# Flamingo block with routed experts on one core: results of 12 of 23 expert blocks summed into token order by one-hot products, expert offsets read by one register load, first products of 15 blocks from split operands

## The chip, the cores and the metric

The kernel runs on one NeuronCore of a Trainium2 chip. The time is the device time of one launch in microseconds (us), the median of three runs. The engines are TensorE (PE; its weight loads are shown as PEld), VectorE (DVE), ScalarE (ACT), GpSimd (POOL) and SyncE (SP); SP, ACT and POOL also issue DMAs.

## The reference, cut to what matters

```python
# x [2,512,128]; ctx_1024 [2,77,128]; w12 [8,512,128]; w3 [8,128,256]; gate_w [8,128]
def xattn(q_in, k_v):                    # one head, 128 wide
    q, k, v = q_in @ Wq + bq, k_v @ Wk + bk, k_v @ Wv + bv
    return softmax(einsum('bid,bjd->bij', q, k) * 128 ** -0.5) @ v
def ffn(x):
    scores = einsum('btd,ed->bte', x, gate_w)
    topk_scores, topk_idx = top_k(scores, 2)
    probs = softmax(topk_scores)
    h12 = einsum('btd,ehd->bteh', x, w12)          # per expert
    hidden = silu(h12[..., :256]) * h12[..., 256:]
    expert_out = einsum('bteh,edh->bted', hidden, w3)
    return sum over the two chosen experts of probs * expert_out
x = x + tanh(g_xattn[0]) * xattn(layernorm(x), ctx_1024)
x = x + tanh(g_ffn[0]) * ffn(layernorm(x))
```

All data is float32. There are 1024 tokens and two experts for each, so 2048 choices.

## The kernel before, in words

Every engine has one hand-written program; the order of its instructions is the order of the code, and engines meet at semaphores. A semaphore of the kernel's own, `s_chain`, makes VectorE wait for its own earlier results where one instruction reads what the last one wrote (`chain`, `note`, `all_noted`).

The work has four stages.

1. **Attention and choice.** The 1024 tokens lie in 8 tiles of 128 (4 for each of the two batches). VectorE takes the scores (`sims`), ScalarE the exponentials (`exps`), TensorE the products (`attend`). For two tiles at a time `choose(k)` finds each token's two best experts; `residuals(k)` makes the first residual sum x2; `second_stats`, `variances` and POOL's `power` give its norm, and `normalise` (VectorE, L434) writes the normed rows `x2_n`.
2. **Sorting the choices.** `rank` on TensorE and `ranks`, `block_starts` and `slots` on VectorE give each of the 2048 choices a place in one of 23 blocks of 128 rows. A block belongs to one expert, and some places stay empty. `slot_hot` (L454) are 16 one-hot matrices; their products with `blk_hot` (L696) give `row_at`, the token row of every place. The normed rows go to DRAM (`rows_scr`, L205). POOL then issues 23 indirect DMAs, one for each block, which gather its 128 rows into `xs` (L261).
3. **The block loop.** TensorE first reads the 23 expert offsets from `expert_at` into registers (L701). Block q then takes: a transpose of `xs` (`x_transpose`, L710), a copy of it by ScalarE to `xs_col` (L332), the first product of 512 columns with the expert's weights (`up`, L716), Silu by ScalarE (L338), the multiplication by VectorE (`hidden`, L546), two transposes (L724), a copy by ScalarE (L344), the second product (`down`, L734) and a copy to `y` by VectorE (L550). In TensorE's program the parts of four blocks alternate: transpose of block q+1, `up(q)`, `hidden_transposes(q-1)`, `down(q-2)`.
4. **Back to tokens.** After its 23 gathers, POOL issues one indirect DMA for each block, which writes the block's rows to the places of their choices in `done_scr` in DRAM (L267). SP waits for all 23, reads them back in token order as `ys` (L208), and VectorE weights both results of a token by its probabilities and adds them to x2 (L567, L571); four DMAs write the output.

Between the stages `keep_warm(n)` gives TensorE n products of 512 columns of float16 zeros (L578), whose results nobody reads.

Of the kernel before, what the change touches and what calls it, by code (L numbers as in the profile page):

```python
# [4 lines left out]
F32 = mybir.dt.float32  # L5
F16 = mybir.dt.float16
I32 = mybir.dt.int32
U32 = mybir.dt.uint32
ALU = mybir.AluOpType
# [29 lines left out]
COLS_B = C_BV + DX  # L39
# [4 lines left out]
def build(nc, x, params_a, params_q, params_b, weights, out, rows_scr, done_scr):  # L44
# [7 lines left out]
    with ExitStack() as ctx:  # L52
# [12 lines left out]
        w_all = sb("w_all", [P, E, WCOL])  # L65
        x_in = sb("x_in", [P, TILES, D])
        ident = sb("ident", [P, P])
        ones_f = sb("ones_f", [P, E])
# [5 lines left out]
        zero_row = sb("zero_row", [P, D])  # L74
        minus_half = sb("minus_half", [P, T])
        table_load = sb("table_load", [P, T])
        number = sb("number", [P, 2, 2, E])
        place = sb("place", [P, P])
# [23 lines left out]
        e_scale = sb("e_scale", [P, TILES])  # L102
        e_col = sb("e_col", [J, QUARTERS, 2 * P])
        x2 = sb("x2", [P, TILES, D])
        x2_n = sb("x2_n", [P, TILES, D])
# [28 lines left out]
        p12 = sb("p12", [P, TILES, 2])  # L134
        xs = sb("xs", [P, BLOCKS, D])
        xs_col = sb("xs_col", [P, 2, P])
        silu = sb("silu", [P, 2, HID])
        hid = sb("hid", [P, 2, HID])
        hid_col = sb("hid_col", [P, 2, HID])
        y = sb("y", [P, BLOCKS, D])  # L140
        ys = sb("ys", [P, CHOICES, D])
        y_one = sb("y_one", [P, TILES, D])
# [12 lines left out]
        ps_h, ps_xs, ps_hid, ps_y = K[0:2], K[2:4], K[4:6], K[6:8]  # L155
# [7 lines left out]
        s_zero_row, s_rows = sem("zero_row_written"), [sem("rows_written0"), sem("rows_written1")]  # L163
# [5 lines left out]
        s_const, s_zeros, s_gates, s_half = sem("pool_consts"), sem("zeros_ready"), sem("gates_ready"), sem("half_gates")  # L169
        s_kps, s_k, s_wq = sem("k_psum"), sem("k_ready"), sem("wq_centred_ready")  # L170
# [11 lines left out]
        s_xn = sem("x2_normed_ready")  # L182
        s_gap, s_tanh = sem("score_gap_ready"), sem("gap_tanh_ready")
        s_xst, s_xsc = sem("block_x_psum"), sem("block_x_ready")
        s_h, s_silu, s_hid = sem("h_psum"), sem("silu_ready"), sem("hidden_ready")
        s_hidt, s_hidc = sem("hidden_transposed_psum"), sem("hidden_columns_ready")
        s_yps, s_y = sem("y_psum"), sem("y_ready")
# [5 lines left out]
        def _(sp):  # L193
# [78 lines left out]
        def _(act):  # L272
# [74 lines left out]
            for q in range(BLOCKS):  # L347
# [6 lines left out]
                if q >= 1:  # L354
                    hidden_columns(q - 1)
# [432 lines left out]
```

## Time and profile before

| What | Value |
|---|---|
| Runs | 107.31, 107.94 and 108.12 us, median 107.94 us |
| Profiled execution | 107.5 us, of which the span of the profile is 105.8 us |
| Busy share of the span | PE 63%, POOL 49%, DVE 45%, PEld 39%, ACT 30% |
| Mean granted TensorE clock | 0.777 of full |

The span begins with the first instruction and ends with the last; 1.7 us of the execution lie around it. A granted clock of 1.0 is 2.4 GHz, one of 0.5 is 1.2 GHz. POOL's busy time is the issue of indirect DMAs. The program's own waits are not busy time.

### The profile page before, as it was taken

To read this page: it belongs to the slowest core of one execution; us is meant where nothing else is said; L and a number is where in the kernel's file an instruction comes from. 1 tells how busy PE (TensorE), PEld (TensorE's weight loads), DVE (VectorE), ACT (ScalarE), POOL (GpSimd) and SP (SyncE) were. 2 spreads that over 40 slices of the span, in tenths; PEclk is the share of its full clock that TensorE was granted. 3 is DMA by queue.
4 is the path that set the end of the run, shared out by engine and by line. 5 is a ranking of instruction groups with operands and counts; after the bars stand their busy time and mean duration, and the time that the engine had idled before them with its cause. 6 is when DMAs were issued, how large, how long until landed. Compare 5 with 4: busy or idle time off the path is not lost.

```text
span 105.8 us, 1482 instructions
## 1 busy us (share of the span) xinstructions
PE 67.0 (63%) x352; PEld 41.3 (39%) x352; DVE 48.0 (45%) x224; ACT 31.5 (30%) x106; POOL 51.7 (49%) x70
## 2 busy tenths in 40 slices
PE   5997889840279800002999999999999999400000
PEld 2496663310133200001446676766766766300000
DVE  1488999998999000000032453424424334200491
ACT  3377870000000000000245565655656644100000
POOL 6462003030000377777777777777777777740000
PEclk9999976996555555555559999999999999955555
DMA  2779930002001112112133213311111111113722
GB/s 57 275 239 409 423 128 0 0 0 99 0 0 44 55 48 51 50 50 50 50 50 65 65 57 36 65 50 50 50 56 50 65 59 50 50 50 102 294 99 99
DMA packets 3929, 9.22 MB, mean 87 GB/s; under 512 B 1009, under 2 KB 1906, under 8 KB 3922
## 3 DMA queue, kind: packets, MB, share of 16 engines
q1 hardware_dynamic: 2162, 5.83, 15.0%
q0 software_dynamic: 1472, 3.02, 10.5%
q10 hardware_dynamic: 288, 0.29, 0.9%
q8 instruction: 3, 0.05, 0.2%
q14 instruction: 4, 0.03, 0.1%
HBM read 6.58 MB, written 2.56 MB: 86 GB/s over the span
## 4 chain that ended last, share of the span: by engine, by line
PE 41%; DVE 25%; DMA 14%; issue 13%; POOL 2%; SPq 1%; ACT 1%; POOLq 0%; DVEq 0%
PE bank L716 21%; PE bank L734 9%; PE bank L724 5%; DVE slot_hot L454 4%; DMA ys<-done_scr 4%; DMA x_in<-x 3%; PE bank L710 3%; DMA xs<-rows_scr,row_at 3%; DMA done_scr<-y,done_at 2%; DVE y_one L567 2%; DVE x_n L434 2%; DVE x L428 2%; DMA rows_scr<-x_n 2%; POOL done_scr L267 2%; PE bank L589 2%
## 5 line engine op out<-in xcount | busy, mean ns | idle before, releaser
L261 POOL DMA_INDIRECT xs<-rows_scr,row_at x23 | 22.0, 955 | 19.0 <-DMA rows_scr<-x_n 12.3
L546 DVE TENSOR_TENSOR hid<-silu,bank 128x256 f32<-128x256 f32 x23 | 9.7, 421 | 40.6 <-ACT silu L338 40.6
L716 PE MATMUL bank<-w_all,xs_col 128*128 x46 | 25.7, 642 | 0.2 <-ACT xs_col L332 0.2
L267 POOL DMA_INDIRECT done_scr<-y,done_at x23 | 22.3, 970 | 7.0 <-issue 5.2
L332 ACT ACTIVATE xs_col<-bank 128x128 f32<-128x128 f32 x23 | 6.3, 277 | 36.6 <-PE bank L710 34.5
L710 PE MATMUL bank<-ident,xs 128*128 128x128 f32 x23 | 6.7, 300 | 12.9 <-issue 12.9
L734 PE MATMUL bank<-w_all,hid_col 128*128 x92 | 14.2, 278 | 0.7 <-ACT hid_col L344 0.7
L338 ACT ACTIVATE silu<-bank 128x256 f32<-128x256 f32 x23 | 8.8, 384 | 16.0 <-PE bank L716 16.0
L578 PE MATMUL bank<-zeros_h 128*128 128x512 f16 x34 | 12.6, 527 | 1.2 <-DVE zeros_h L374 1.2
L734 PEld LDWEIGHTS bank<-w_all,hid_col 128*128 128x128 f32 x92 | 12.1, 192 | 1.1 <-issue 1.1
L246 POOL TENSOR_TENSOR rstd<-var_eps,minus_half 128x4 f32<-128x4 f32 x4 | 4.1, 1032 | 15.4 <-DVE var_eps L392 15.4
L724 PEld LDWEIGHTS bank<-ident,hid 128*128 128x128 f32 x46 | 6.6, 144 | 12.3 <-issue 6.6
L710 PEld LDWEIGHTS bank<-ident,xs 128*128 128x128 f32 x23 | 3.5, 156 | 14.3 <-issue 14.3
L344 ACT ACTIVATE hid_col<-bank 128x256 f32<-128x256 f32 x23 | 8.7, 378 | 1.1 <-PE bank L724 1.1
L724 PE MATMUL bank<-ident,hid 128*128 128x128 f32 x46 | 9.0, 279 | 0.0
L716 PEld LDWEIGHTS bank<-w_all,xs_col 128*128 128x128 f32 x46 | 7.6, 209 | 1.3 <-issue 1.3
L696 PE MATMUL bank<-blk_hot,slot_hot 128*128 128x23 f16 x16 | 3.2, 200 | 7.0 <-DVE slot_hot L454 6.3
L550 DVE COPY y<-bank 128x128 f32<-128x128 f32 x23 | 6.5, 284 | 1.7 <-PE bank L734 1.7
L578 PEld LDWEIGHTS bank<-zeros_h 128*128 128x128 f16 x34 | 3.8, 124 | 6.0 <-issue 3.9
L567 DVE SCALAR_TENSOR_TENSOR y_one<-ys,p,x 128x128 f32<-128x128 f32 x8 | 2.3, 344 | 7.3 <-DMA ys<-done_scr 7.3
L696 PEld LDWEIGHTS bank<-blk_hot,slot_hot 128*128 128x128 f16 x16 | 1.7, 104 | 8.9 <-DVE blk_hot L467 6.7
L454 DVE TENSOR_SCALAR slot_hot<-place,slot,token_no 128x128 f16<-128x128 f32 x16 | 4.2, 337 | 0.0
(108 smaller groups left out, 71.0 us busy)
## 6 DMA issues: line engine op xcount, KB each, us to landing
w_all<-weights SPq DMA_DIRECT2D x4, 768.0 KB, 6.7
ys<-done_scr SPq DMA_DIRECT2D x2, 512.0 KB, 4.3
x_in<-x SPq DMA_DIRECT2D x2, 256.0 KB, 3.4
rows_scr<-x_n SPq DMA_DIRECT2D x2, 256.0 KB, 2.0
out<-y_out SPq DMA_DIRECT2D x4, 128.0 KB, 1.7
xs<-rows_scr,row_at POOLq DMA_INDIRECT x23, 2.7
done_scr<-y,done_at POOLq DMA_INDIRECT x23, 2.2
par_a<-params_a ACTq DMA_DIRECT2D x1, 142.0 KB, 3.3
```

Of the source, the lines that this page charges most:

```text
L261: pool.indirect_dma_start(out=xs[:, q], out_offset=None, in_=rows_scr, in_offset=bass.IndirectOffsetOnAxis(ap=row_at[:, q:q + 1], axis=0)) ...
L267: pool.indirect_dma_start(out=done_scr, in_=y[:, q], in_offset=None, out_offset=bass.IndirectOffsetOnAxis(ap=done_at[:, q:q + 1], axis=0)) ...
L338: act.activation(silu[:, q % 2], ps_h[q % 2][:, 0:HID], ACT.Silu).then_inc(s_silu, 1)
L344: act.activation(hid_col[:, q % 2], ps_hid[q % 2][:, 0:HID], ACT.Copy).then_inc(s_hidc, 1)
L454: dve.tensor_scalar(slot_hot[:, g], place[:], slot[:, g:g + 1], token_no[:, g:g + 1], ALU.is_equal, ALU.mult).then_inc(s_slot, 1)
L546: dve.tensor_tensor(hid[:, q % 2], silu[:, q % 2], ps_h[q % 2][:, HID:2 * HID], ALU.mult).then_inc(s_hid, 1)
L550: dve.tensor_copy(y[:, q], ps_y[q % 2][:, 0:D]).then_inc(s_y, 1)
L578: pe.matmul(bank_[:], zeros_h[:, 0:P], zeros_h[:], start=True, stop=True)
L710: pe.transpose(ps_xs[q % 2][:, 0:P], xs[:, q], ident[:]).then_inc(s_xst, 1)
L716: pe.matmul(ps_h[q % 2][:], xs_col[:, q % 2], w_flat[:, bass.ds(at[q], 2 * HID)], start=True, stop=True).then_inc(s_h, 1)
L724: last = pe.transpose(pair(ps_hid[q % 2], j, P), pair(hid[:, q % 2], j, P), ident[:])
L734: last = pe.matmul(ps_y[q % 2][:, 0:D], pair(hid_col[:, q % 2], j, P), w_flat[:, bass.ds(at[q] + (2 * HID + j * D), D)], start=j == 0, sto ...
```

## The change

- **Results to tokens.** Only blocks 0 to 10 (`SCATTERED = 11`) still go to DRAM by indirect DMA, and SP reads them back as soon as these are written. Their DRAM rows are cleared beforehand from a tile of zeros (POOL fills `ys`, SP writes it to `done_scr`). For blocks 11 to 22 VectorE makes a one-hot matrix `whose` of 128 x 1024 (slot against token), and TensorE multiplies the block's result by it and adds into two PSUM banks (`to_tokens`), which hold the sum over blocks for all tokens. The result is split into `y_hi` and `y_lo` of type float32r, so this takes four products of 512 columns for each block. At the end ScalarE copies the two banks, TensorE transposes them in 8 pieces, and VectorE adds them to `base`, the sum of `ys` and x2.
- **Probabilities** travel with the gathered rows: `x2_n` and `rows_scr` have 130 columns instead of 128. VectorE works out `p_slot` for each block with two instructions on one column, and ScalarE multiplies by it while it copies the result (`results`, now on ScalarE). The tanh of the score gap moves ahead of the loop.
- **Split operands.** From block 8 on `up` is three float32r products (hi·hi, hi·lo, lo·hi) of 512 columns instead of one float32 product. ScalarE makes `w_hi` of all experts ahead of the loop (8 copies of 128 x 512); VectorE makes `w_lo` of expert q in iteration q of the loop, and `xs_lo` for each block from 8 on.
- **One register load.** The 23 offsets are read by one instruction.
- **Choices by batch.** `choose` and `residuals` treat four tiles in place of two, `ranks` both batches in one pass; the gate's tanh is put into `v_ext` (now made by ScalarE) instead of into `e_scale`. The bias of v is added by a product of one row.
- **Norm on ScalarE.** VectorE makes `shift_n`; ScalarE writes `x2_n`. `place` and with it the input of the `slot_hot` instructions is float16 now. `row_numbers` stands ahead of `block_experts`.
- **Banks.** Transposed x, transposed hidden and result of a block share one of four PSUM banks; banks 6 and 7 take the sums.
- `keep_warm` has 6, 12 and 10 passes in place of 2, 4, 4, 8 and 10.

```diff
+SCATTERED = 11
+SPLIT_FROM = 8
+ROW = D + 2
...
+            sp.wait_ge(s_clear, 1)
+            sp.dma_start(choice_rows, ys[:]).then_inc(s_cleared, 16)
             for b in range(B):
                 sp.wait_ge(s_xn, T * (b + 1))
+                sp.wait_ge(s_p, 2 * (b + 1))
                 sp.dma_start(token_rows[:, b * T:(b + 1) * T], x2_n[:, b * T:(b + 1) * T]).then_inc(s_rows[b], 16)
-            sp.wait_ge(s_done, 16 * BLOCKS)
+            sp.wait_ge(s_cleared, 16)
+            sp.wait_ge(s_done, 16 * SCATTERED)
...
+            pool.iota(token_col[:], pattern=[[1, TILES], [TILES, P]], base=1, channel_multiplier=0,
+                      allow_small_or_imprecise_dtypes=True).then_inc(s_const, 1)
+            pool.memset(ys[:], 0.0).then_inc(s_clear, 1)
...
-            for q in range(BLOCKS):
+            for q in range(SCATTERED):
                 pool.wait_ge(s_y, q + 1)
...
+            def w_high(e):
+                act.wait_ge(s_w[e // 2], 16)
+                act.activation(w_hi[:, e, 0:2 * HID], w_all[:, e, 0:2 * HID], ACT.Copy).then_inc(s_whi, 1)
+
+            def normalise(b):
+                act.wait_ge(s_shift, b + 1)
+                for t in range(b * T, (b + 1) * T):
+                    act.activation(x2_n[:, t, 0:D], x2[:, t], ACT.Identity, bias=shift_n[:, t:t + 1],
+                                   scale=rstd[:, TILES + t:TILES + t + 1]).then_inc(s_xn, 1)
...
+            def results(q):
+                act.wait_ge(s_yps, q + 1)
+                act.wait_ge(s_ps, q + 1)
+                if q >= SCATTERED + 2:
+                    act.wait_ge(s_acc, q - SCATTERED - 1)
+                act.activation(y[:, q] if q < SCATTERED else y_hi[:, q % 2], ps_y(q), ACT.Copy,
+                               scale=p_slot[:, q:q + 1]).then_inc(s_y, 1)
...
             for q in range(BLOCKS):
+                if q + 1 < BLOCKS and q + 1 >= SPLIT_FROM:
+                    x_low(q + 1)
                 hidden(q)
...
+                block_probabilities(q)
+                if q < E and SPLIT_FROM < BLOCKS:
+                    w_low(q)
+                if q - 1 >= SCATTERED:
+                    whose_rows(q - 1)
+                if q - 2 >= SCATTERED:
+                    results_low(q - 2)
+            results_low(BLOCKS - 2)
+            whose_rows(BLOCKS - 1)
+            results_low(BLOCKS - 1)
...
+            def whose_rows(q):
+
+                if q >= SCATTERED + 2:
+                    dve.wait_ge(s_acc, q - SCATTERED - 1)
+                dve.tensor_scalar(whose[:, q % 2], token_col[:], row_f[:, q:q + 1], None, ALU.is_equal).then_inc(s_whose, 1)
...
-            at = [pe.value_load(expert_at[0:1, q:q + 1], min_val=0, max_val=(E - 1) * WCOL) for q in range(BLOCKS)]
+            _, at = nc.values_load_multi_w_load_instructions(expert_at[0:1, 0:BLOCKS], engines=[mybir.EngineType.PE],
...
+                    pe.wait_ge(s_wlo, E)
+                    pe.matmul(ps_h[q % 2][:], xs_hi[:, q % 2], w_hi_flat[:, here], start=True, stop=False)
+                    pe.matmul(ps_h[q % 2][:], xs_hi[:, q % 2], w_lo_flat[:, here], start=False, stop=False)
+                    pe.wait_ge(s_xlo, q - SPLIT_FROM + 1)
+                    pe.matmul(ps_h[q % 2][:], xs_lo[:, q % 2], w_hi_flat[:, here], start=False, stop=True).then_inc(s_h, 1)
...
+                for b in range(B):
+                    of = whose[:, q % 2, b * T:(b + 1) * T].rearrange("p t n -> p (t n)")
+                    pe.matmul(ps_acc[b][:], y_hi[:, q % 2], of, start=q == SCATTERED, stop=False, skip_group_check=True)
+                    last = pe.matmul(ps_acc[b][:], y_lo[:, q % 2], of, start=False, stop=q == BLOCKS - 1,
+                                     skip_group_check=True)
```

What stands in a row on TensorE between the last products of the sorting stage and the first block, before; the ISA rows check the register's value and work on it, and load and ISA rows come 23 times:

```order
L578 MATMUL bank<-zeros_h 128x512 x8
L696 MATMUL bank<-blk_hot,slot_hot 128x23 x16
L578 MATMUL bank<-zeros_h 128x512 x10
L701 TENSOR_LOAD expert_at
L701 ISA x2
...
L710 MATMUL bank<-ident,xs 128x128 x2
L716 ISA
```

And at the same place now:

```order
L705 MATMUL bank<-zeros_h 128x512 x12
L818 MATMUL bank<-blk_hot,slot_hot 128x23 x16
L705 MATMUL bank<-zeros_h 128x512 x10
L823 TENSOR_LOAD expert_at
L838 MATMUL bank<-ident,xs 128x128 x2
L846 ISA
```

One load is left of 23, and none of the rows between.

TensorE late in the loop, one block before, with the bank numbers:

```order
L710 MATMUL bank3<-ident,xs 128x128
L716 ISA
L716 MATMUL bank0<-w_all,xs_col 128x512
L724 MATMUL bank5<-ident,hid 128x128 x2
L734 ISA
L734 MATMUL bank6<-w_all,hid_col 128x128
L734 ISA
L734 MATMUL bank6<-w_all,hid_col 128x128
L710 MATMUL bank2<-ident,xs 128x128
```

TensorE late in the loop now; the rows with `whose` are `to_tokens` of block q-3:

```order
L850 REGISTER_ALU
L850 MATMUL bank1<-w_lo,xs_hi 128x512
L852 MATMUL bank1<-w_hi,xs_lo 128x512
L857 MATMUL bank2<-ident,hid 128x128 x2
L863 ISA
L863 MATMUL bank5<-w_all,hid_col 128x128
L863 ISA
L863 MATMUL bank5<-w_all,hid_col 128x128
L874 MATMUL bank6<-whose,y_hi 128x512
L875 MATMUL bank6<-whose,y_lo 128x512
L874 MATMUL bank7<-whose,y_hi 128x512
L875 MATMUL bank7<-whose,y_lo 128x512
```

Where one float32 product of 512 columns stood there are three (the first, hi by hi, stands ahead of the piece shown), and four more follow the second product.

VectorE late in the loop, two blocks before, with the bank numbers:

```order
L550 COPY y<-bank7 128x128
L546 TENSOR_TENSOR hid<-silu,bank0 128x256
L550 COPY y<-bank6 128x128
L546 TENSOR_TENSOR hid<-silu,bank1 128x256
L550 COPY y<-bank7 128x128
```

And one block now:

```order
L651 TENSOR_TENSOR xs_lo<-bank2,xs_hi 128x128
L657 TENSOR_TENSOR hid<-silu,bank1 128x256
L643 TENSOR_TENSOR p_gap<-xs 128x1
L644 SCALAR_TENSOR_TENSOR p_slot<-p_gap,is_second,xs 128x1
L663 TENSOR_SCALAR whose<-token_col,row_f 128x1024
L667 SCALAR_TENSOR_TENSOR y_lo<-bank3,p_slot,y_hi 128x128
```

Two instructions a block have become six. The one of 1024 columns has two buffers and waits for the products that read its buffer two blocks earlier (`accumulated_psum`).

## Rows read from the trace of the kernel before

**Rows 1.** The page: the span.

```profile
span 105.8 us, 1482 instructions
```

**Rows 2.** Chain that ended last, 28 to 50 us: start, length, what.

```profile
28.08 4.10 DVE slot_hot L454 x16
32.17 1.04 DVE x_n L434 x4
33.23 2.00 DMA rows_scr<-x_n
...
36.12 2.77 DMA xs<-rows_scr,row_at
38.90 10.69 issue
```

**Rows 3.** Line 701 alone: minimum/median/maximum ns, first and last start.

```profile
L701 PEldq TENSOR_LOAD <-expert_at x23: 293/301/707, 34.1 to 48.7; - x23
```

**Rows 4.** Page, groups: busy us, mean ns | idle before, what ended it.

```profile
L261 POOL DMA_INDIRECT xs<-rows_scr,row_at x23 | 22.0, 955 | 19.0 <-DMA rows_scr<-x_n 12.3
...
L267 POOL DMA_INDIRECT done_scr<-y,done_at x23 | 22.3, 970 | 7.0 <-issue 5.2
```

**Rows 5.** Same chain, one block of the loop.

```profile
64.28 0.22 PE bank L724 x2
64.50 0.45 PE bank L734 x4
64.94 0.11 PE bank L710
65.05 0.86 PE bank L716 x2
```

**Rows 6.** Same chain, its end.

```profile
90.27 0.30 DVE y L550
...
93.16 2.23 DMA done_scr<-y,done_at
95.40 3.84 DMA ys<-done_scr
...
103.10 0.53 DVE y_out L571 x2
```

**Rows 7.** Groups of instructions by line and form, VectorE and ScalarE.

```profile
L546 DVE TENSOR_TENSOR hid<-silu,bank 128x256 f32<-128x256 f32 x23 | 9.7, 421 | 40.6 <-ACT silu L338 40.6
...
L332 ACT ACTIVATE xs_col<-bank 128x128 f32<-128x128 f32 x23 | 6.3, 277 | 36.6 <-PE bank L710 34.5
L454 DVE TENSOR_SCALAR slot_hot<-place,slot,token_no 128x128 f16<-128x128 f32 x16 | 4.2, 337 | 0.0
...
L567 DVE SCALAR_TENSOR_TENSOR y_one<-ys,p,x 128x128 f32<-128x128 f32 x8 | 2.3, 344 | 7.3 <-DMA ys<-done_scr 7.3
...
L434 DVE TENSOR_SCALAR x_n<-x,moments,rstd 128x128 f32<-128x128 f32 x8 | 2.2, 336 | 0.0
...
L413 DVE SCALAR_TENSOR_TENSOR sc<-bank,e_scale,xg 128x8 f32<-128x8 f32 x8 | 1.4, 221 | 0.1
...
L448 DVE SCALAR_TENSOR_TENSOR slot<-blk,rank 128x8 f32<-128x8 f32 x2 | 0.3, 166 | 0.1
```

**Rows 8.** Groups from 28 to 37 us: the zero products after the one-hot ones.

```profile
L578 PE MATMUL bank<-zeros_h 128*128 128x512 f16 x10 | 4.4, 630 | 0.0
```

**Rows 9.** Chain, the second block's first product.

```profile
52.77 1.71 PE bank L716 x2
```

**Rows 10.** Windows: length, busy of PE, PEld, DVE, ACT, POOL; granted clock, DMA share, GB/s.

```profile
54.00:55.00 1.00, 1.00 (x5) 0.73 (x4) 0.07 (x1) 0.44 (x2) 0.81 (x1) 0.50 0.35 74
...
56.00:57.00 1.00, 1.00 (x9) 0.91 (x8) 0.44 (x2) 0.74 (x3) 0.69 (x2) 1.00 0.18 25
```

**Rows 11.** Chain, two steps ahead of the sorting stage.

```profile
17.07 0.21 DVE e_scale L409
...
22.60 1.11 DVE x_n L434 x4
```

More of the change, by code:

```diff
@@ L451, in slots, with choose @@
[L451 to L453 removed]
+            def choose(b):
+                of = slice(b * T, (b + 1) * T)
+                dve.wait_ge(s_exp, (b + 1) * T)
+                chain(dve.reciprocal(e_inv[:, of], e_sum[:, of]))
+                for k in (2 * b, 2 * b + 1):
+                    dve.wait_ge(s_o, k + 1)
+                    dve.wait_ge(s_xg, k + 1)
+                    for t in (2 * k, 2 * k + 1):
+                        made = note(dve.scalar_tensor_tensor(out=sc[:, t], in0=pair(ps_o[k], t % 2, DX)[:, D:DX],
+                                                             scalar=e_inv[:, t:t + 1], in1=xg[:, t], op0=ALU.mult,
+                                                             op1=ALU.add))
+                for i in range(T):
+                    dve.wait_ge(s_chain, made - T + 1 + i)
+                    most = note(dve.max(best[:, b * T + i], sc[:, b * T + i]))
+                for i in range(T):
+                    dve.wait_ge(s_chain, most - T + 1 + i)
+                    note(dve.max_index(which[:, b * T + i], best[:, b * T + i], sc[:, b * T + i]))
+                all_noted()
+                n = CHOICES // B
+                dve.tensor_tensor(hot[:, b * n:(b + 1) * n].rearrange("p (i r) e -> p i r e", r=2), number[:],
+                                  which[:, of, 0:2].unsqueeze(3).broadcast_to([P, T, 2, E]), ALU.is_equal).then_inc(s_hot, 1)
@@ new lines, in residuals, with shifts @@
+            def residuals(b):
+                for t in range(b * T, (b + 1) * T):
+                    note(dve.scalar_tensor_tensor(out=x2[:, t], in0=pair(ps_o[t // 2], t % 2, DX)[:, 0:D],
+                                                  scalar=e_inv[:, t:t + 1], in1=x_in[:, t], op0=ALU.mult, op1=ALU.add))
+            def shifts(b):
+                of, of2 = slice(b * T, (b + 1) * T), slice(TILES + b * T, TILES + (b + 1) * T)
+                dve.wait_ge(s_rstd, B + b + 1)
+                dve.scalar_tensor_tensor(out=shift_n[:, of], in0=moments[:, of2, 0], scalar=-1.0, in1=rstd[:, of2],
+                                         op0=ALU.mult, op1=ALU.mult).then_inc(s_shift, 1)
@@ L746, in _ @@
                     down(q - 2)
+                if q - 3 >= SCATTERED:
+                    to_tokens(q - 3)
             down(BLOCKS - 2)
             hidden_transposes(BLOCKS - 1)
+            to_tokens(BLOCKS - 3)
             down(BLOCKS - 1)
+            to_tokens(BLOCKS - 2)
+            to_tokens(BLOCKS - 1)
+            for b in range(B):
+                pe.wait_ge(s_accc, b + 1)
+                for i in range(T):
+                    last = pe.transpose(pair(ps_fin[2 * b + i // 2], i % 2, P), acc_col[:, b, i * P:(i + 1) * P], ident[:])
+                    if i % 2:
+                        last.then_inc(s_fint, 1)
 def kernel(x, ctx_1024, g_xattn, g_ffn, L0_xattn_Wq, L0_xattn_bq, L0_xattn_Wk, L0_xattn_bk, L0_xattn_Wv,
```

350 lines of the change are left out of this document (197 added, 153 removed).

## The prediction, made before the changed kernel had run

> **What bounds the kernel now.** I read the chain that ended last first, since a busy share says nothing of a kernel with stages. It has four parts. Up to 32.17 us VectorE is at work nearly without a break: attention, choice, sorting, at the end 16 one-hot instructions in 4.10 us [rows 2]. Then come the norm of the second batch (1.04 us), its DMA to DRAM (2.00 us) and the first gather, landed at 36.12 + 2.77 = 38.90 us [rows 2]. Then nothing that the chain can name for 10.69 us [rows 2]: TensorE's queue holds 23 register loads, and line 701 shows them from 34.1 to 48.7 us [rows 3], so one every (48.7 − 34.1) / 22 = 0.66 us with the instructions that belong to it. The loop starts at 49.59 us. One block in it is 0.11 + 0.86 + 0.22 + 0.45 = 1.64 us, all of it TensorE [rows 5]. After the last block come 15.5 us of tail: copy, two indirect writes, landing at 95.4 us, the read back 3.84 us, sixteen VectorE instructions, the output [rows 1, 6].
>
> One queue stands beside this chain. POOL issues one indirect DMA in 0.955 or 0.970 us and idles about 0.30 us after each (7.0 us for 23 by the second row) [rows 4], so 1.26 us each. From 36.12 us on, 46 of them take 58 us, to about 94 us. So **register loads alone would buy almost nothing**: the blocks would be done ten microseconds sooner, and POOL would still write results until 93 or 94 us. Only less work on POOL and fewer register loads together shorten the kernel.
>
> **The change, part by part.** The sum is made on the profiled execution, 107.5 us, of which the span is 105.8 [rows 1], so 1.7 us lie around it; the median of the runs is 107.94, so 0.44 us more.
>
> *Up to the one-hot instructions.* On VectorE's chain a small step takes 0.17 to 0.21 us [rows 11]. Gone are four `e_scale` and two `e_inv` (1.0), two `hot` (0.4), four steps of the second `ranks` (0.8), the norm of the first batch (1.11 [rows 11]) and `v_ext`, whose wait and work I put at 0.4: 3.7 us. Added are `shift_n` (0.2), a later start, because POOL fills two large tiles ahead of its `rstd` (0.3), and a wait in the first `choose`: it now wants exponentials of four tiles while ScalarE also makes `v_ext` (0.6). Net −2.6; with the 1.1 that is set against the gain doubled or halved, −1.5 to −3.1.
>
> *The 16 one-hot instructions.* Their first operand is float16 now. They start every 0.26 us (4.10 / 16 [rows 2]), a small step every 0.2. So between 0 and 16 × 0.1 = −1.6; I take −0.5, since their form gives no sign of which (336 and 337 ns with float32 and float16 output [rows 7]). They end at 32.17 − 3.1 = 29.1.
>
> *To the first gather.* `shift_n` 0.2; four norms on ScalarE, which I price as on VectorE, 1.1 (bounds 0.9 and 1.4, 277 ns for a copy of that size [rows 7]); 2.0 for the DMA; 0.9 before POOL starts (33.23 + 2.00 to 36.12) and 2.77: landed at **36.1** instead of 38.90. ScalarE's eight copies of weights stand ahead of these norms, but in a time in which it was idle, 34.5 us long before its first copy in the loop [rows 7]; the clearing of the result rows (1 MB) follows the weights in SP's queue and ends long before.
>
> *The register load.* One of 23: 0.3 to 0.7 us [rows 3]; the ten zero products run meanwhile. The loop starts with the gather, at 36.1 instead of 49.59: **−13.5 us**.
>
> *Blocks 0 to 7.* TensorE's work is the same, gathers land every 1.26 us and TensorE needs 1.64. It started before at half clock, 0.50 until 55 us and 1.00 from 56 us on [rows 10]; zero products of 4.4 us ahead of it did not raise it [rows 8], so I take the same again. `up(8)` started at 65.05, that is 15.5 us into the loop [rows 5]; now at 51.6. VectorE has in these blocks the multiplication 0.42, two steps on one column 0.4, `w_lo` of 512 columns: from 421 ns for 256 [rows 7] about 0.7. That is 1.5, below 1.64.
>
> *The stall at block 8.* `up(8)` waits for `w_lo` of all eight experts, and the eighth is made in iteration 7 behind `hidden(7)` and `p_slot`: 0.86 us after `up(7)` the multiplication is done, then 0.4 and 0.7, together 1.95; TensorE has 0.78 us of other work. **+1.2**: 52.8.
>
> *Price of a float32r product.* No row shows one. At half clock a float32 product of 512 columns takes 1.71 us [rows 9] and a float16 one 0.44 [rows 8]. These are the ends: at full clock 0.86 and 0.22. I take 0.22, since each is a single instruction without the pair of records that float32 has; what the other value would do is a rival below. The Trainium skill, "FP8 and Floating Point Precision", section "TensorE Precision Notes", says that true float32 takes four passes and that a reduced form cuts float32 to 22 bits. By that a float32r product is one pass, 0.22; the trace has 1.71 / 0.44 = 3.9 for the four.
>
> *Blocks 8 to 13.* 0.11 + 3 × 0.22 + 0.22 + 0.45 = 1.44 a block. ScalarE has four instructions a block now, two of 128 columns at 0.28 [rows 7] and two of 256 at some 0.1 more, together 1.3, and stays under it. Six: 8.6, to 61.4.
>
> *Blocks 14 to 22.* Four more products: 1.44 + 0.88 = 2.32. VectorE has `xs_lo` 0.29, multiplication 0.42, two small steps 0.4, `whose`, `y_lo` 0.34. `whose` compares 1024 columns. Upper end: 128 columns take 336 ns [rows 7], the other 896 at 1.05 ns (as in `hid`) 0.94: 1.27. Lower end: half the rate, 0.75. I take the lower one, because `x_n`, with two scalars from memory, takes 336 ns where `y_one` with one takes 344, though one such scalar costs 221 − 166 = 55 ns [rows 7]; so the one-input form seems to run its columns faster. With it VectorE has 2.2 and TensorE bounds. `whose(q-1)` waits for `to_tokens(q-3)`, and behind it are queued `y_lo(q-2)` and the next block's `xs_lo` and `hidden`; from that wait to the next one 0.75 + 0.34 + 0.29 + 0.42 + 0.4 pass, still inside 2.32. Nine blocks are 20.9; with 0.1 a block for handing over between engines that are this close, 21.7: 83.1.
> The Trainium skill, "VectorE: DVE Perf Modes", section "The perf-mode tier table", has one-input operations on float32 in SBUF at two elements a cycle and 16-bit ones at four. It would make `whose` 0.75 and save 0.5 in the one-hot instructions.
>
> *Tail.* From there `down(21)` and transposes 0.67, `to_tokens(20)` waits for `y_lo(20)` behind `whose(21)` and ends at 2.1, `down(22)` 2.5, `to_tokens(21)` and `(22)` 4.3; ScalarE copies and eight transposes to 5.4. VectorE is free of `y_lo(22)` at 3.3 and has four additions of 512 columns, 2.7 us, to 6.0; four of 256, to 7.4. Output as before, 105.8 − 103.63 = 2.2 [rows 1, 6]. **9.6**, to 92.7, where before 15.5 stood.
>
> *POOL.* Gathers from 33.3 to 62.3, 11 writes to 76.2, landing 78.4, read back 82.3. VectorE asks for it at 86.4. Hidden, with 4 us to spare.
>
> Sum: 92.7 + 1.7 = 94.4, on the median's scale **94.8 us**, 13.1 less than before. Of these 13.5 come ahead of the loop, 5.9 from the tail; the loop gives back 6.3 (47.0 us instead of 40.7).
>
> **The rivals.**
> *A. `whose` at one element a cycle.* VectorE then has 2.7 to 2.8 a block and bounds blocks 14 to 22: +4, **98.8**. For it: float32 on both sides; against it the 336 ns. 0.18.
> *B. Float32r as slow as float32: slower than before.* On the path are 15 × 3 + 12 × 4 = 93 such products. Each 0.01 us on one costs 0.9; at 0.43 (half the price of float32) that is 19.5 us: **114**. It decides from 0.36 us on. For it: its operands are as wide as float32 ones, and a float32 transpose of 128 columns takes 0.11 us [rows 5], twice 128 columns at 2.4 GHz. Against it only the form. 0.10.
> *C. POOL slows down.* If VectorE's new instructions stretch POOL's 1.26 to 1.6, its 34 DMAs end 11 us later, and the read back comes 7 us after it is asked for: **102**. The issue took 955 ns with VectorE idle and 970 ns with it at work [rows 4], which speaks against it. The Trainium skill, "GPSIMD Engine Reference", section "1. Specifications", says that the two engines contend when VectorE runs a two-port mode or reads two SBUF inputs, as `w_lo` does. No row here shows that. 0.06.
> *D. The load of 23 registers still costs 0.3 us for each.* 7 us from about 34: the loop starts 5 us later, **99.7**. 0.04.
> *E. The granted clock is up when the loop starts*, as there is less idle time ahead of it: the first three blocks took 7.3 us where 4.9 would do, **92.6**. 0.12.
>
> **How the numbers follow.** My own case has 0.50 and with the bounds of its unknown terms 92.8 to 97; A, C, D, E and B as said. 91.0 to 101.0 holds all but B, C and some of the edges, a little over 0.8. A measurement of this kernel tells a difference from none at about 1%; faster than that are all cases but B, of which a small part would land near no change: faster 0.89, same 0.02, slower 0.09.
>
> **What would show it.** The register load should be one row of under 1 us; the first transpose should wait for the gather and start near 36 us; products L849 to L875 should last 0.22 us; `up(8)` should wait for `w_lo`; `whose` should be near 0.75 us and TensorE without gaps in blocks 14 to 22; the read back should have landed before VectorE asks. I am wrong if a float32r product lasts over 0.3 us, or if VectorE or POOL is what TensorE waits for late in the loop.

## The result and the profile after

The change made the kernel slower. The median is 119.3 us (118.3 to 121.17, five runs) against 108.04 us (107.31 to 108.16, five runs on the same chip): a ratio of 1.101, with a 95% interval of 1.094 to 1.108. The profiled execution took 120.68 us, its span is 118.0 us. The forecast was 94.8 us, within 91.0 to 101.0, and had a span of 92.7 us, so 25.3 us have to be explained. The profiled one is one of the longer executions of this kernel; the spans of two others were 117.1 and 116.5 us.

The page's first lines, of the kernel after:

```profile
span 118.0 us, 1666 instructions
PE 84.7 (72%) x425; PEld 55.3 (47%) x425; DVE 65.2 (55%) x266; ACT 50.4 (43%) x153; POOL 45.3 (38%) x64
```

No engine is near full, though from the first gather on the forecast had TensorE nearly without gaps. The reader should now look for what TensorE waits for. The waits of the kernel after (engine, line, releaser: us in total, times, longest):

```profile
PE bank L838 <- DVE y_lo L667: 10.0, 8, 1.6
PE bank L838 <- ACT y L443: 6.0, 11, 0.6
DVE whose L663 <- PE bank L875: 5.0, 10, 1.1
```

Line 838 is the transpose of a block's gathered rows, the *first* step of a block. It waits for `y` (line 443) and `y_lo` (line 667), which are the *last* steps of an earlier block. The code says why. All products of block q that are narrower than a bank go to bank `2 + q % 4`:

```python
def x_transpose(q):
    pe.wait_ge(s_xs[q], 16)
    if q >= 4:
        pe.wait_ge(s_y, q - 3)
    if q >= SCATTERED + 4:
        pe.wait_ge(s_ylo, q - SCATTERED - 3)
    pe.transpose(ps_xs(q), xs[:, q, 0:D], ident[:]).then_inc(s_xst, 1)
```

Block q may enter the bank only when block q−4 has left it. Four banks sound like room for four blocks. But TensorE's order is transpose of q+1, `up(q)`, `hidden_transposes(q-1)`, `down(q-2)`, `to_tokens(q-3)`, so four blocks are always open, and the transpose that comes next needs the bank whose result TensorE made one or two steps before.

The chain in blocks 0 to 7, kernel after (start, us, what), one period of it, which answers to [rows 5]:

```profile
48.34 0.30 PE bank L838
48.64 1.06 PE bank L846 x2
...
50.00 0.38 ACT hid_col L436
...
50.38 0.38 ACT y L443
...
50.90 0.30 PE bank L838
```

From one transpose to the next pass 50.90 − 48.34 = 2.56 us, where [rows 5] have 1.64. The chain leaves TensorE after `up` and goes over ScalarE, which has `silu` (from 49.72 us), `hid_col` and `y` in its queue, of which only `y` is what the next transpose wants. The products also count for more in this chain, 1.06 for 0.86 and 0.30 for 0.11, though the granted clock is 1.00 here. Only half of that is slower work; the last section takes it apart. Blocks 8 to 13 have the same ring with 2.40 us.

The chain in blocks 14 to 22, kernel after, again one period:

```profile
82.12 0.35 DVE y_lo L667
...
82.61 0.30 PE bank L838
82.91 0.42 PE bank L849
...
85.15 0.25 PE bank L875
...
85.42 0.04 DVE whose L663
85.46 0.64 issue
86.09 0.35 DVE y_lo L667
...
86.58 0.30 PE bank L838
```

(The chain gives `whose` 0.04 us and books the rest of its 0.75 as "issue", the time until `y_lo` begins.) This is a closed ring: `to_tokens` frees a `whose` buffer, `whose` (0.75 us) lets VectorE go on to `y_lo` (0.35 us), `y_lo` frees the bank, and only then comes the next transpose, with the whole of TensorE's block behind it. 2.79 us of TensorE and 1.18 us of VectorE stand in a row: 3.97 us a block instead of the 2.32 + 0.1 of the forecast.

Ahead of the loop, the chain of the kernel after, answering to [rows 2]:

```profile
25.77 3.57 DVE slot_hot L559 x16
...
29.44 1.66 ACT x_n L396 x4
...
31.11 2.05 DMA rows_scr<-x_n
...
35.59 2.58 DMA xs<-rows_scr,row_at
...
38.21 0.47 PE bank L838
```

The one register load, answering to [rows 3] (duration in ns: least, median, most; then first and last start):

```profile
L823 PEldq TENSOR_LOAD <-expert_at x1: 2576/2576/2576, 31.0 to 31.0; - x1
```

Three groups of the page after (columns as in [rows 4] and [rows 7]), the first answering to [rows 4], the last to `whose`, which no row of before showed:

```profile
L316 POOL DMA_INDIRECT xs<-rows_scr,row_at x23 | 23.0, 998 | 16.9 <-DMA rows_scr<-x_n 10.2
L838 PE MATMUL bank<-ident,xs 128*128 128x128 f32 x23 | 7.3, 319 | 20.1 <-DVE y_lo L667 10.0
L663 DVE TENSOR_SCALAR whose<-token_col,row_f 128x1024 fp32r<-128x1024 f32 x12 | 9.1, 756 | 5.0 <-PE bank L875 5.0
```

Each prices one thing that the forecast had to guess or left as it was: the gather's issue is still about 1 us, 20.1 us of idle time of TensorE stand ahead of the 23 transposes, and `whose` is fast.

### The profile page after: what moved, and what is told of

The parts are those of the page before. It is cut to its first block, busy times and chain, and to the rows that moved or that the text cites. A ratio compares the mean times of both kernels' runs of the same rounds, so it can differ in the third digit from the quotient of the medians.

```text
span 118.0 us, 1666 instructions
## 1 busy us (share of the span) xinstructions
PE 84.7 (72%) x425; PEld 55.3 (47%) x425; DVE 65.2 (55%) x266; ACT 50.4 (43%) x153; POOL 45.3 (38%) x64
## 4 chain that ended last, share of the span: by engine, by line
PE 52%; DVE 18%; ACT 11%; issue 11%; DMA 4%; POOL 1%; DVEq 0%; ACTq 0%; POOLq 0%
PE bank L846 9%; PE bank L838 6%; PE bank L849 5%; PE bank L874 5%; PE bank L875 5%; PE bank L863 4%; ACT hid_col L436 4%; ACT y L443 4%; PE bank L852 3%; DVE slot_hot L559 3%; PE bank L850 3%; DVE y_lo L667 3%; PE bank L705 2%; DMA xs<-rows_scr,row_at 2%; PE bank L857 2%
## 5 line engine op out<-in xcount | busy, mean ns | idle before, releaser
L838 PE MATMUL bank<-ident,xs 128*128 128x128 f32 x23 | 7.3, 319 | 20.1 <-DVE y_lo L667 10.0
L323 POOL DMA_INDIRECT done_scr<-y,done_at x11 | 11.3, 1025 | 3.4 <-issue 2.7
L424 ACT ACTIVATE xs_hi<-bank 128x128 fp32r<-128x128 f32 x15 | 4.2, 278 | 19.3 <-PE bank L838 19.3
L663 DVE TENSOR_SCALAR whose<-token_col,row_f 128x1024 fp32r<-128x1024 f32 x12 | 9.1, 756 | 5.0 <-PE bank L875 5.0
L846 PE MATMUL bank<-w_all,xs_col 128*128 x16 | 11.2, 793 | 0.0
L874 PE MATMUL bank<-whose,y_hi 128*128 128x512 f32 x24 | 10.4, 434 | 0.5 <-DVE y_lo L667 0.5
L875 PE MATMUL bank<-whose,y_lo 128*128 128x512 f32 x24 | 9.4, 392 | 0.0
L651 DVE TENSOR_TENSOR xs_lo<-bank,xs_hi 128x128 fp32r<-128x128 f32 x15 | 4.4, 292 | 9.1 <-ACT xs_hi L424 9.0
L849 PE MATMUL bank<-w_hi,xs_hi 128*128 x15 | 7.3, 488 | 0.5 <-ACT xs_hi L424 0.5
L424 ACT ACTIVATE xs_col<-bank 128x128 f32<-128x128 f32 x8 | 2.2, 276 | 9.3 <-PE bank L838 9.3
L852 PE MATMUL bank<-w_hi,xs_lo 128*128 x15 | 6.0, 398 | 0.0
```

The costliest lines, as they stand in the source:

```text
L323: pool.indirect_dma_start(out=done_scr, in_=y[:, q], in_offset=None, out_offset=bass.IndirectOffsetOnAxis(ap=done_at[:, q:q + 1], axis=0)) ...
L838: pe.transpose(ps_xs(q), xs[:, q, 0:D], ident[:]).then_inc(s_xst, 1)
L846: pe.matmul(ps_h[q % 2][:], xs_col[:, q % 2], w_flat[:, here], start=True, stop=True).then_inc(s_h, 1)
L849: pe.matmul(ps_h[q % 2][:], xs_hi[:, q % 2], w_hi_flat[:, here], start=True, stop=False)
L874: pe.matmul(ps_acc[b][:], y_hi[:, q % 2], of, start=q == SCATTERED, stop=False, skip_group_check=True)
L875: last = pe.matmul(ps_acc[b][:], y_lo[:, q % 2], of, start=False, stop=q == BLOCKS - 1, skip_group_check=True)
```

## The experiments

Every kernel below was measured beside the kernel before on the same chip. Two theories stood against each other at first: the shared banks put the blocks in series, or VectorE and the `whose` buffers set the pace by themselves.

### Banks arranged anew

```diff
-            return K[2 + q % 4][:, 0:P]                      # ps_xs
+            return K[2 + q % 2][:, 0:P]
-            return K[2 + q % 4][:, P:P + HID]                # ps_hid
+            return K[2 + q % 2][:, P:P + HID]
-            return K[2 + q % 4][:, P + HID:P + HID + D]      # ps_y
+            return K[4 + q % 2][:, 0:D]
 def x_transpose(q):
-                if q >= 4:
-                    pe.wait_ge(s_y, q - 3)
-                if q >= SCATTERED + 4:
-                    pe.wait_ge(s_ylo, q - SCATTERED - 3)
 def hidden_transposes(q):
+                if q + 2 < BLOCKS:
+                    pe.wait_ge(s_xsc, q + 3)
+                    if q + 2 >= SPLIT_FROM:
+                        pe.wait_ge(s_xlo, q + 3 - SPLIT_FROM)
 def down(q):
+                if q >= 2:
+                    pe.wait_ge(s_y, q - 1)
+                if q >= SCATTERED + 2:
+                    pe.wait_ge(s_ylo, q - SCATTERED - 1)
```

> The changed kernel with another use of the four PSUM banks of the loop and nothing else: transposed x and transposed hidden of a block share one of two banks, its result has one of two other banks. No instruction is added or taken away; the transpose of a block no longer waits for the copy of the result of the block four before it. Theory T (the ring of four shared banks makes that transpose wait for ScalarE's result copy, and from block 15 on for VectorE's y_lo too): blocks 0 to 7 fall from 2.56 us to about 1.64, 8 to 13 from 2.40 to about 1.5, 14 to 22 from 3.97 to 2.4; the whole 92 to 97 us. Rival S (ScalarE's four instructions a block, or their order, set the pace): blocks 0 to 13 stay at 2.4 to 2.6 us, the whole 103 us or more. Rival F (the seven float32r products a block and VectorE's one-hot matrix are the price): late blocks stay above 3.5 us, the whole 105 us or more.

Measured: 106.38 us (105.25 to 106.55) against 107.65, ratio 0.982 (0.975 to 0.989). Against after that is 13 us. The blocks at full clock ahead of `up(8)` came back to 1.63 to 1.68 us each. But it is not all: blocks 8 to 13 took about 2.0 us where 1.5 was expected. Chain of this kernel, blocks 14 to 22:

```profile
76.41 0.34 DVE y_lo L667
76.76 0.21 DVE xs_lo L651
...
77.10 0.41 PE bank L857 x2
```

and its wait:

```profile
PE bank L857 <- DVE xs_lo L651: 6.4, 14, 0.6
```

Line 857, the hidden transposes, shares a bank with the transposed rows of the block two later, so it waits for that block's `xs_lo`, and `xs_lo` is queued on VectorE behind `whose` and `y_lo`. One sharing was taken away, another put in; a late block took 3.26 us where 2.4 was expected. The expected 92 to 97 us were missed by 9 for a reason of the experiment's own making, and that reason is the same kind of wait once more.

### The register load alone, in the kernel before

```diff
-            at = [pe.value_load(expert_at[0:1, q:q + 1], min_val=0, max_val=(E - 1) * WCOL) for q in range(BLOCKS)]
+            _, at = nc.values_load_multi_w_load_instructions(expert_at[0:1, 0:BLOCKS], engines=[mybir.EngineType.PE], ...)
```

> The kernel before with only its 23 register loads replaced by one. Theory P (POOL's 46 indirect DMAs stand beside the chain and end at about 94 us whatever TensorE does): 106.5 to 108, within 1% of before, with the last block done about ten microseconds earlier and POOL without a break to about 93 us of the span. Rival (POOL has slack because its writes wait for results): 98 to 100 us.

Measured: 107.74 us (107.42 to 108.25) against 107.65, ratio 1.000 (0.997 to 1.003). The load is one row of 2513 ns. Its chain at the end:

```profile
93.44 2.22 DMA done_scr<-y,done_at
...
95.67 3.75 DMA ys<-done_scr
```

The last group of second products starts at 81.66 us of this kernel and at 91.02 us of the kernel before, so the blocks are done 9.4 us sooner. But with 23 results to write, POOL goes on without a break and its last write lands at 95.66 us. This is the forecast's claim that loads alone buy almost nothing, shown.

### Four buffers for `whose`, banks as in after

```diff
-        whose = sb("whose", [P, 2, TILES, P], F32R)
+        whose = sb("whose", [P, 4, TILES, P], F32R)
-                if q >= SCATTERED + 2:
-                    dve.wait_ge(s_acc, q - SCATTERED - 1)
+                if q >= SCATTERED + 4:
+                    dve.wait_ge(s_acc, q - SCATTERED - 3)
```
with `q % 4` in place of `q % 2` where `whose` is used.

> The changed kernel with four buffers for the one-hot matrix instead of two, banks as they are; so whose no longer waits for the products of the block before. Theory T: the late blocks run in series (products of 512 columns, then whose, then y_lo, then the transpose); with whose out of that series they fall from 3.97 us to 2.7 to 3.1, the first fourteen stay at 2.56 and 2.40, the whole 107 to 111 us. Rival F: late blocks stay at 3.8 or above, no change within 2%.

Measured: 115.75 us (113.97 to 116.8) against 107.65; these runs give no interval, so no ratio stands here. The medians of this kernel and of after are 3.6 us apart, the spans of the profiled executions 4.8 (113.2 and 118.0). That is clearly less than the 8 to 12 us expected. The timeline of this kernel, TensorE and then VectorE (start, us, engine, line, what; in brackets the idle time before and its releaser):

```profile
81.03 0.30 PE L838 MATMUL bank<-ident,xs 128*128 128x128 f32 x1 [0.68 <-DVE y_lo L667]
84.48 0.30 PE L838 MATMUL bank<-ident,xs 128*128 128x128 f32 x1 [0.68 <-DVE y_lo L667]
```
```profile
83.33 0.75 DVE L663 TENSOR_SCALAR whose<-token_col,row_f 128x1024 fp32r<-128x1024 f32 x1
83.99 0.34 DVE L667 SCALAR_TENSOR_TENSOR y_lo<-bank,p_slot,y_hi 128x128 fp32r<-128x128 f32 x1
```

`whose` waits for nobody now (no bracket), and still the transpose waits for `y_lo`: the period is 3.45 us, where 2.7 to 3.1 was expected and after has 3.97. The rival, that the `whose` buffers alone make the ring, falls. `y_lo` is behind `hid` of the current block in VectorE's own queue, `hid` needs this block's `up`, and `up` needs the transpose. The bank closes that ring too. The `whose` buffers are worth 0.5 us of a late block, and that only while the banks are shared: in "Each stage its own bank" below there are two of them, as in after, and a late block takes 2.38 us.

### No split operands, banks as in after

```diff
-SPLIT_FROM = 8
+SPLIT_FROM = BLOCKS
```

> The changed kernel without split operands in the first product: one float32 product in every block, no w_hi, w_lo, xs_hi, xs_lo; the split of the results stays. Theory T: the first product lies in the series in either form, so blocks 8 to 13 go from 2.40 to 2.56 us and the late ones from 3.97 to about 4.1; the stall at block 8 is gone; the whole 118 to 122 us. Rival F: 115 us or less.

Measured: 120.34 us (119.58 to 120.94) against 107.65, ratio 1.115 (1.107 to 1.122). The transposes of this kernel's chain:

```profile
73.75 0.30 PE bank L838
...
77.89 0.30 PE bank L838
```

4.14 us a late block, 0.17 more than after. Float32r is not what made the kernel slow; in a ring of steps every product counts fully, and three float32r ones are shorter than the pair of float32. This one came out as expected.

### Each stage its own bank

The sum of the first experiment, mended: transposed rows in bank 2, transposed hidden in bank 3, results in banks 4 and 5. Each wait is for a copy that ScalarE or VectorE makes early.

```diff
-            return K[2 + q % 4][:, 0:P]                      # ps_xs
+            return K[2][:, 0:P]
-            return K[2 + q % 4][:, P:P + HID]                # ps_hid
+            return K[3][:, 0:HID]
-            return K[2 + q % 4][:, P + HID:P + HID + D]      # ps_y
+            return K[4 + q % 2][:, 0:D]
 def x_transpose(q):
-                if q >= 4:
-                    pe.wait_ge(s_y, q - 3)
-                if q >= SCATTERED + 4:
-                    pe.wait_ge(s_ylo, q - SCATTERED - 3)
+                if q >= 1:
+                    pe.wait_ge(s_xsc, q)
+                if q >= SPLIT_FROM + 1:
+                    pe.wait_ge(s_xlo, q - SPLIT_FROM)
 def hidden_transposes(q):
+                if q >= 1:
+                    pe.wait_ge(s_hidc, q)
 def down(q):
+                if q >= 2:
+                    pe.wait_ge(s_y, q - 1)
+                if q >= SCATTERED + 2:
+                    pe.wait_ge(s_ylo, q - SCATTERED - 1)
```

> The changed kernel with a third use of the same four banks: transposed x has one, transposed hidden one, the results have two. Every use of a bank now comes at least one block after the last read of it. Theory T (only the order in which a bank comes free held the loop): blocks 8 to 13 fall to 1.5 us (2.0 in the first rearrangement, where the hidden transposes waited for xs_lo of the next block but one), the late ones from 3.26 to 2.4, TensorE bound all the way; the whole 94 to 97 us. Rival V (VectorE and its one-hot matrix of 1024 columns bound the late blocks): late blocks stay at 3.0 or above, the whole 101 us or more.

Measured: **97.77 us** (96.52 to 97.91) against 108.05, ratio 0.904 (0.899 to 0.909). The instructions and their operands are those of after; only which bank a product goes to and what is waited for differ, and the kernel is 21.5 us shorter than after. Page and chain, one late block:

```profile
span 95.9 us, 1712 instructions
```
```profile
73.26 0.11 PE bank L838
73.37 0.23 PE bank L849
...
75.41 0.23 PE bank L881
75.64 0.11 PE bank L838
```

Everything in between is TensorE as well, without a gap: 2.38 us a block, where the forecast had 2.32 and 0.1 for handing over.

### The same without split operands

```diff
-SPLIT_FROM = 8
+SPLIT_FROM = BLOCKS
```

> The kernel of e5_ring_free with one float32 first product in every block (no split of x and weights). If TensorE bounds the loop there, 15 blocks get 0.86 instead of 0.69 us dearer, so 0.17 to 0.2 each, 2.5 to 3.0 us, less the stall at block 8 of about 1: 1 to 2.5 us slower than e5. If VectorE bounds it, it is faster than e5, since xs_lo and w_lo are gone.

Measured: 97.70 us (96.63 to 99.53) against 108.05, ratio 0.898 (0.893 to 0.904): no difference from the one with split operands. A miss. Its chain in a late block:

```profile
72.31 0.11 PE bank L838
...
74.87 0.11 PE bank L838
```

A late block takes 2.56 us for 2.38, so the split saves 0.18 on each of nine, 1.6 us, and 0.4 on blocks 8 to 13 together (9.8 for 9.4 us). But `up(8)` starts at 52.20 us here and at 54.03 with the split, because there it waits for the last `w_lo`, 1.2 us by the group's row of that kernel:

```profile
L849 PE MATMUL bank<-w_hi,xs_hi 128*128 x15 | 7.1, 476 | 1.2 <-DVE w_lo L638 1.2
```

Of these 1.83 us 1.26 are that wait; 0.57 were there already at the products of block 7 and before, from a start 0.19 us sooner and a clock that was up at 42 us, where it was 0.57 in the stretch from 42 to 43 us with the split. So the split's own balance is 2.0 − 1.26 = 0.7 us, and the runs cannot tell it from nothing.

### The same with 23 register loads

```diff
-            _, at = nc.values_load_multi_w_load_instructions(expert_at[0:1, 0:BLOCKS], engines=[mybir.EngineType.PE], ...)
+            at = [pe.value_load(expert_at[0:1, q:q + 1], min_val=0, max_val=(E - 1) * WCOL) for q in range(BLOCKS)]
```

> The kernel of e5_ring_free with the 23 register loads of before. Loads begin near 31 us and take 15, so the loop starts near 46.5 instead of 38 us; its first blocks find all rows landed: 8 to 9 us slower than e5. If something else held the loop back (gathers, POOL), 3 us or less.

Measured: 106.03 us (105.49 to 106.12) against 108.05, ratio 0.981 (0.975 to 0.987): 8.3 us slower than with one load. Its chain shows the wait of [rows 2] back again:

```profile
36.88 9.65 issue
46.53 0.46 PE bank L836
```

Together with the second experiment this is the pair that the forecast opened with: the one load is worth nothing while POOL writes 23 results, and 8.3 us once it writes 11.

### Thirteen blocks written, ten by products

With the banks apart and split operands:

```diff
-SCATTERED = 11
+SCATTERED = 13
```

> The kernel of e5_ring_free with 13 blocks written to DRAM and 10 brought to tokens by products. Two blocks less cost TensorE 2 x 0.93 = 1.9 us, and POOL gets two more indirect DMAs, 2.6 us. If POOL still has its slack of some 3 us, 1.5 to 2 us faster than e5; if the read back becomes late, as slow or slower.

Measured: 96.42 us (95.01 to 98.64) against 108.05, ratio 0.885 (0.879 to 0.891). That is 1.35 us under the kernel with 11 written by the medians and 2.0 us by the ratios, about as expected. But in the profiled execution (97.65 us, above the median) the read back lands last (chain of this kernel):

```profile
85.38 3.69 DMA ys<-done_scr
89.09 0.70 DVE y_both L691
```

VectorE waits 2.5 us for it. TensorE's last transposes are done at 89.27 us there; with the 4.0 us that follow them in the next kernel the span would be 93.3 us instead of 95.9, which is what the two shortest executions have (93.2 and 93.4). That those did not wait for the read back is an estimate from these numbers; no trace shows it.

and without split operands:

```diff
-SCATTERED = 11
+SCATTERED = 13
-SPLIT_FROM = 8
+SPLIT_FROM = BLOCKS
```

> A better version, from what the last runs gave: the free bank order, no split of the first product, 13 blocks written to DRAM. Without w_lo POOL issues its gathers in 0.94 us throughout, so 13 writes end some 2.6 us later than the 11 of e6 and the read back lands at about 85.6 us of the span, ahead of VectorE. Two blocks less of products: 1.9 us faster than e6, about 95.8 us. If the read back becomes what VectorE waits for, 96.5 to 98.

Measured: 96.27 us (95.88 to 97.09) against 107.92, ratio 0.894 (0.889 to 0.898), 0.5 us above the expected 95.8. SP issues the read back at 81.87 us here, where it was 85.38 us with the split, and VectorE takes up `ys` at 86.87 us without waiting.

### The first product ahead of the second transpose

```diff
             for q in range(BLOCKS):
+                if q == 0:
+                    up(0)
                 if q + 1 < BLOCKS:
                     x_transpose(q + 1)
-                up(q)
+                if q > 0:
+                    up(q)
```

on top of the last one.

> The kernel of e9 with the first product of block 0 ahead of the transpose of block 1, so that the loop starts with the first gather and not with the second (37.0 and 38.2 us in the changed kernel). If the gathers bound the start only there, 0.5 to 1.2 us faster than e9; if the blocks after it wait for their gathers or the half clock is what counts, no difference.

Measured: 96.71 us (95.22 to 97.54) against 107.92, ratio 0.898 (0.893 to 0.903): no difference. The first product now starts with the first gather, in the half-clock stretch, and the second transpose then waits for the end of that product instead (chain of this kernel):

```profile
36.97 2.07 PE bank L846 x2
39.04 0.23 PE bank L838
```

The second product starts at 40.16 us; in the order as it was, in the kernel that this one is built on, at 40.54. These 0.4 us are not the new order's: in this execution POOL issues the first gather at 33.14 us and in the other at 34.03. Counted from the first gather, the second product starts 0.5 us later than before. So nothing of the 1.24 us between the two gathers was won, because a product at half clock (2.07 us) stands in the way of the second transpose.

The last three stand close together (ratios 0.885, 0.894 and 0.898). The intervals of the first two overlap, and so do those of the last two; those of the first and the third do not, but they were measured on different chips, each against its own run of before. Whether the split of the first product pays with 13 blocks written was not settled. All three beat both kernels: 10 to 11.5% under before, 19% under after.

## Why the prediction was wrong

**The step that failed** is "*Blocks 0 to 7.* TensorE's work is the same", and with it the sums for blocks 8 to 13 and 14 to 22. They add up the work of each engine in a block and take the largest. That is the time of a block only if the steps of neighbouring blocks may overlap. The change's part on banks, one of its eight, was never priced: it puts three stages of a block into one bank of a ring of four. Two engines are then kept from one bank by semaphores, and the transpose of block q waits for the last copy out of block q−4. The largest was replaced by a sum: 2.56 us a block for the forecast's 1.64 in blocks 0 to 7, 2.40 for 1.44 in blocks 8 to 13, 3.97 for 2.4 in blocks 14 to 22. The forecast did follow one ring, that of the `whose` buffers, and found it inside 2.32 us; that was right, since with the banks apart this wait is still there and a late block takes 2.38 us. It did not follow the one over the banks.

The Trainium skill, "PSUM — Partial Sum Buffer", section "PSUM bank collisions raise a hardware error", says to guard PSUM by bank and quadrant, not by address, so that a copy out of one part of a bank and a product into another exclude each other. It is the reason for which the waits cannot just be dropped. No run here shows a collision; leaving the waits out without moving the banks was not tried.

| Term | Forecast | After | Banks apart |
|---|---|---|---|
| Block 1's transpose starts | 36.1 | 38.2 | 38.2 |
| From there to `up(8)` | 16.7 | 21.2 | 15.9 |
| Blocks 8 to 13 | 8.6 | 15.6 | 9.4 |
| Blocks 14 to 22 | 21.7 | 32.7 | 22.2 |
| Tail | 9.6 | 10.3 | 10.3 |
| Span | 92.7 | 118.0 | 95.9 |

Differences of after to the forecast: 2.1 + 4.5 + 7.0 + 11.0 + 0.7 = 25.3 us. The three rows of the loop add up to 69.5 us in after, to 47.0 in the forecast and to 47.5 with the banks apart, so moving the banks took away 22.0 of the 22.5 us. By medians the same move is worth 21.5 us. So the cause is shown, not argued.

- **The start** was 2.1 us too early. Slots were as forecast, −2.3 at their beginning for −2.6, and 3.57 us for 16 of them (−0.53 for −0.5). Four norms on ScalarE took 1.66 us, above the upper bound of 1.4, since the row that I priced them by was a plain copy. And I let the loop begin with the first gather, though the second transpose is ahead of the first product and needs the second: the two transposes start at 36.97 and 38.21 us, 1.24 us apart. That makes 0.3 + 0.56 + 1.24 = 2.1.
- **The register load** was put at 0.3 to 0.7 us and lasts 2.58 us. From 31.0 to 33.6 us it lies beside the norm and its DMA and costs nothing. Rival D (0.3 us each) and my own case (0.3 to 0.7 for all) both missed: from these two points it is 0.10 us for each further register, (2.58 − 0.29) / 22; no other number of registers was measured.
- **Float32r products** took 0.23 us for 0.22: rival B did not happen, and the end on which "slower" hung in my forecast was the wrong one.
- **`whose`** took 0.756 us for 0.75, so rival A did not happen. The size came out right, but the argument for it was weak: the two rows from which the forecast takes 55 ns for a scalar differ also in that only one of them reads a bank. The Trainium skill, "VectorE: DVE Perf Modes", section "The perf-mode tier table", is borne out by it, and by the 0.53 us that the one-hot instructions saved where the estimate from its rates was 0.5.
- **The stall at block 8** did not appear in after, where the ring gave VectorE all the time it wanted (the page's group of the first split products has 0.5 us of waiting in all, for `xs_hi`). With the banks apart it is there, 1.2 us as forecast.
- **The clock** (rival E, which did not happen): it was 0.50 until 44 us, 6 us into the loop, as in [rows 10]. (By its own terms, 7.3 − 4.9, that rival's price is 92.4 us, not 92.6.) Windows of the kernel after (stretch and its length; busy time and count of PE, PEld, DVE, ACT, POOL; granted clock; DMA share; GB/s):

```profile
41.00:44.00 3.00, 3.00 (x7) 1.39 (x6) 2.42 (x8) 0.94 (x3) 2.39 (x3) 0.50 0.19 50
44.00:47.00 3.00, 2.45 (x11) 1.25 (x10) 1.49 (x5) 1.30 (x4) 2.39 (x3) 0.95 0.31 50
```

- **Rival C** named something that happens, in a small size; see the last section. POOL's 34 DMAs stayed hidden in after.

The chance of slower was 0.09, all of it from one instruction whose price was unknown. None of it stood for a wait, although the new kernel's code has both, `wait_ge(s_y, ...)` and `wait_ge(s_ylo, ...)`, in the transpose of the next block, a place with everything of that block behind it. My own durations would have done. Early: transpose and `up` 0.97, then ScalarE's queue 0.38 + 0.38 + 0.28, together 2.0 us and the hand-overs, more than 1.64. Measured are 1.36 for the first two, 1.04 for ScalarE and 0.16 for hand-overs: 2.56. Late: 2.32 for TensorE, then `whose` 0.75 and `y_lo` 0.34, together 3.4 us.

## What to carry to other kernels

A block of a software pipeline costs the largest of its engines' work only while every ring of waits takes less than that. A buffer that is shared between its first and its last step makes a long ring. Where a change gives several stages one buffer, or one PSUM bank, follow the new wait once around the queues and compare the length of that ring with the busiest engine: here 3.97 against 2.38 us. Four banks for four open blocks left none to spare; giving each stage its own one or two banks took no more banks and was worth 21.5 us.

## What the runs showed of the hardware

- **One load of 23 registers is not one load's price.** It lasts 2.58 us (2.51 in the second experiment), a load of one register 0.29 to 0.71 us [rows 3]. With what belongs to it, each of 23 costs 0.66 us, together 15.2, so the one instruction saves 12.6 us of TensorE's queue.
- **A gather that POOL issues during VectorE's `w_lo` takes longer.** Timelines of POOL and of VectorE with the banks apart and the split:

```profile
48.37 1.33 POOL L316 DMA_INDIRECT xs<-rows_scr,row_at  x1 [0.30 <-ACT y L443]
```
```profile
48.20 0.69 DVE L638 TENSOR_TENSOR w_lo<-w_all,w_hi 128x512 fp32r<-128x512 f32 x1
```

and of POOL without the split:

```profile
47.86 0.94 POOL L316 DMA_INDIRECT xs<-rows_scr,row_at  x1 [0.30 <-ACT y L443]
```

The four issues that begin while one of the last four `w_lo` is running take 1.32 to 1.34 us instead of 0.94. One that is already under way when a `w_lo` begins does not: at 43.35 and 44.59 us of the same kernel such issues take 0.94. In the kernel after, where a `w_lo` is nearly over when the issue begins (48.24 and 48.73 us), it takes 1.02. So the time at which the issue begins decides. The Trainium skill, "GPSIMD Engine Reference", section "1. Specifications", says that an operation of VectorE with two SBUF inputs contends with POOL, and the trace agrees. With 11 blocks written, all of it hid behind TensorE; with 13 and the split SP issued the read back 3.5 us later than without the split, 2.3 of it because POOL's last issue was later. `whose`, which has one input, meets POOL too: without the split, so without any `w_lo`, two gathers beside a `whose` took 1.23 and 1.33 us. The other way round, `whose` is 813 ns in the mean with the banks apart (0.97 to 1.00 us in three of twelve), where it meets POOL's writes, and 756 ns in after.
- **What the chain counts for a product depends on what stands beside it.** At a granted clock of 1.00 the chain has 0.11 us for a transpose of 128 columns behind a product and 0.30 behind a wait, 0.86 and 1.06 for the float32 `up`, 0.23 and 0.42 for the float32r one. The timelines show that the rows themselves differ less: 0.27 and 0.30 us for the transpose, 1.02 and 1.12 for `up`. Products in a row overlap, so that the next one starts 0.11 us after a transpose begins; in after it starts 0.22 us after it. From the start of the transpose to the end of `up` it is 1.13 us in a row (64.78 to 65.91 us in the kernel before) and 1.34 behind a gap (48.34 to 49.68 us in after). So of the 0.4 us that each block of after pays, about 0.2 are slower work behind the gap, and about 0.2 are overlap that is lost because the ring waits for the end of a product. Whether the 0.2 behind the gap are the loading of weights that could not be done ahead was not measured.
